# Residual of two attentions added by TensorE through float32 identity products

## What was changed

Before the projection TensorE multiplies each tile of `h` by the identity, in float32, into the bank that the projection then adds to. VectorE's addition is gone; for the two norms behind the attentions its statistics read PSUM. ScalarE copies each bank to `h` once the statistics of that bank's tiles are taken, and the normalised rows wait for this copy.

```diff
+            def residual_first(layer):
+                pe.wait_ge(h_biased, layer + 1)
+                pe.wait_ge(A[layer]["o_ready"], len(GROUPS))
+                for t in range(TILES):
+                    m = rows_of(t)
+                    mm(token_out(t), ident[0:m, 0:m], h[0:m, t, :], t % 2 == 0, False)
...
-                        last = mm(token_out(t), stat, w[:, part, at:at + EMBED], k == 0, k == len(passes) - 1)
+                        last = mm(token_out(t), stat, w[:, part, at:at + EMBED], False, k == len(passes) - 1)
...
                 turn_outputs(3)
+                residual_first(layer)
                 if layer == 0:
                     pe.wait_ge(att_lo_ready, 3)
                 rows_product(w, (2 * chunk, 2 * chunk + EMBED), s["ot_lo"], s["proj_done"])
...
+            def keep_residual(layer):
+                for k in range(3):
+                    act.wait_ge(stats_ready, TILES * (2 * layer + 1) + min(2 * k + 2, TILES))
+                    copy(bank_of(h, k), bank_sums(k)).then_inc(h_ready, 1)
...
             attention(0)
+            keep_residual(0)
             feature_hi(1)
...
             attention(1)
+            keep_residual(1)
             act.wait_ge(factor_ready, 1)
...
                 def tile_stats(t):
-                    dve.wait_ge(h_ready, 3 * stage + t // 2 + 1)
-                    dve.bn_stats(stats[:, t, :], h[:, t, :]).then_inc(stats_ready, 1)
+                    if stage % 2:
+                        m = rows_of(t)
+                        dve.wait_ge(A[stage // 2]["proj_done"], t // 2 + 1)
+                        dve.bn_stats(stats[0:m, t, :], token_out(t)).then_inc(stats_ready, 1)
+                    else:
+                        dve.wait_ge(h_ready, 3 * stage + t // 2 + 1)
+                        dve.bn_stats(stats[:, t, :], h[:, t, :]).then_inc(stats_ready, 1)
...
                     if stage == 3:
                         dve.wait_ge(late_in, 16)
+                        dve.wait_ge(h_ready, 3 * stage + t // 2 + 1)
...
                         dve.wait_ge(rstd_ready, len(PARTS) * stage + k + 1)
+                        if stage == 1:
+                            dve.wait_ge(h_ready, 3 * stage + k + 1)
...
-            def add_output(layer):
-                def add_bank(k):
-                    if k == 0:
-                        dve.wait_ge(h_biased, layer + 1)
-                    dve.wait_ge(A[layer]["proj_done"], k + 1)
-                    tt(bank_of(h, k), bank_sums(k), bank_of(h, k), add).then_inc(h_ready, 1)
-                return add_bank
+            def nothing_to_add(k):
+                pass
...
-            norm(1, add_output(0))
+            norm(1, nothing_to_add)
...
-            norm(3, add_output(1))
+            norm(3, nothing_to_add)
```

## What the kernel has to compute

```python
h = h + _L0_attn_ref(_layernorm(h, axis=-1), ...)      # ... ends in out @ w_proj + b_proj
h = h + _L0_ffn_ref(_layernorm(h, axis=-1), ...)
h = h + _L1_attn_ref(_layernorm(h, axis=-1), ...)      # ... ends in out @ w_proj + b_proj
h = h + _L1_ffn_ref(_layernorm(h, axis=-1), ...)       # x + out, with its own rms norm of x inside
```

## Baseline

| | before |
|---|---|
| median of 3 runs | 314.52 us (314.31 to 315.13) |
| profiled execution, its own time | 315.39 us |
| its span in the trace | 313.6 us |
| TensorE (PE) busy | 300.9 us, 96% |
| VectorE (DVE) busy | 233.4 us, 74% |
| ScalarE (ACT) busy | 142.7 us, 46% |
| GpSimd (POOL) busy | 119.0 us, 38% |
| chain that ended last, by engine | PE 64%, DVE 23%, ACT 5%, DMA 3%, issue 3%, POOL 1% |

### One profiled run, no edit

The page is one execution under the profiler, slowest core; times in us unless marked ns, Lnnn a source line. Parts: engine busy times, 40 slices in busy tenths (PEclk is TensorE's granted clock), DMA queues, the critical chain, the costliest instruction groups (busy, mean ns, idle before and its releaser), DMA issues.

```text
span 313.6 us, 6078 instructions
## 1 busy us (share of the span) xinstructions
PE 300.9 (96%) x2404; PEld 281.5 (90%) x2404; DVE 233.4 (74%) x491; ACT 142.7 (46%) x258; POOL 119.0 (38%) x135
## 2 busy tenths in 40 slices
PE   8989999989999999999899999889999999999995
PEld 8989988877999999997887798769999999999995
DVE  3678966786968797989835669657677877777784
ACT  5629922317233333322952232786254344535451
POOL 5061394834300838002645504000457546550200
PEclk9999999999999999999999999999999999999999
DMA  7999237002009070004047000014967777635101
GB/s 248 419 393 315 99 129 252 26 0 102 0 3 347 7 276 0 2 0 141 0 140 260 18 3 1 0 48 152 329 218 217 264 242 220 210 118 146 48 2 58
DMA packets 12268, 42.77 MB, mean 136 GB/s; under 512 B 1392, under 2 KB 2112, under 8 KB 11600
## 3 DMA queue, kind: packets, MB, share of 16 engines
q1 hardware_dynamic: 8704, 27.44, 25.6%
q0 software_dynamic: 3536, 14.95, 14.1%
HBM read 41.89 MB, written 0.49 MB: 135 GB/s over the span
## 4 chain that ended last, share of the span: by engine, by line
PE 64%; DVE 23%; ACT 5%; DMA 3%; issue 3%; POOL 1%; SPq 0%; DVEq 0%; ACTq 0%; POOLq 0%
PE ps L599 60%; DVE hid_lo L1211 5%; DVE prod L1647 4%; DVE hid L1211 4%; ACT hid_hi L1014 3%; DVE lin L1652 3%; DMA gate_bc<-values_by_rows 2%; PE ps L732 2%; DMA values_by_rows<-score_rows 1%; PE ps L763 1%; DVE hn L1253 1%; DVE stats L1223 1%; DVE hn L1211 1%; POOL rstd L459 1%; ACT gate_bc L1014 1%
## 5 line engine op out<-in xcount | busy, mean ns | idle before, releaser
L482 POOL TENSOR_TENSOR f<-f_raw,f 128x386 fp32r<-128x386 f32 (+2 forms) x76 | 76.3, 1032 | 88.3 <-DMA f<-in_ffn 42.0
L599 PE MATMUL ps<-x_hi,f 128*128 128x296 f32 x288 | 64.5, 305 | 2.9 <-ACT act L1159 1.8
L599 PE MATMUL ps<-x_rest,f 128*128 128x296 f32 x288 | 62.6, 298 | 0.0
L599 PE MATMUL ps<-f,hid_hi 128*128 128x192 f32 (+3 forms) x375 | 58.7, 290 | 0.6 <-DVE hid_lo L1211 0.6
L1211 DVE TENSOR_TENSOR hid_lo<-hid,hid_hi 128x592 fp32r<-128x592 f32 (+1 forms) x49 | 43.6, 894 | 16.2 <-ACT hid_hi L1014 15.3
L599 PEld LDWEIGHTS ps<-f,hid_hi 128*128 128x128 f32 (+1 forms) x375 | 49.3, 182 | 1.1 <-DVE hid_lo L1211 0.7
L599 PEld LDWEIGHTS ps<-x_hi,f 128*128 128x128 f32 x288 | 45.7, 189 | 4.5 <-issue 2.5
L599 PEld LDWEIGHTS ps<-x_rest,f 128*128 128x128 f32 x288 | 46.7, 188 | 0.0
L599 PE MATMUL ps<-x_lo,f 128*128 128x296 f32 x144 | 43.0, 299 | 0.0
L1112 ACT ACTIVATE hid<-ps,cl 128x296 f32<-128x296 f32 x48 | 24.3, 508 | 39.2 <-PE ps L599 32.3
L599 PE MATMUL ps<-f,hid_lo 128*128 128x192 f32 (+1 forms) x240 | 38.8, 265 | 0.0
(11 more groups left out here) (169 smaller groups left out, 520.3 us busy)
## 6 DMA issues: line engine op xcount, KB each, us to landing
f_raw<-in_ffn SPq DMA_DIRECT2D x8, 769.0 KB, 4.2
f<-in_ffn POOLq DMA_DIRECT2D x8, 769.0 KB, 4.6
f_raw<-in_ffn SPq DMA_DIRECT2D x4, 1344.0 KB, 6.2
f<-in_ffn POOLq DMA_DIRECT2D x4, 1344.0 KB, 7.5
gate_bc<-values_by_rows SPq DMA_DIRECT2D x14, 296.0 KB, 3.9
f_raw<-in_ffn SPq DMA_DIRECT2D x8, 288.0 KB, 4.6
f<-in_ffn POOLq DMA_DIRECT2D x8, 288.0 KB, 4.7
gate_bc<-values_by_rows SPq DMA_DIRECT2D x14, 148.0 KB, 4.7
```

What stands on the lines that cost most here:

```text
L482: last = pool.tensor_tensor(lo[:, at:to], raw[:, at:to], hi[:, at:to].bitcast(F32), ALU.subtract)
L599: return pe.matmul(o, lhs, rhs, start=start, stop=stop, skip_group_check=True)
```

## Measured

Run time went up by 0.73%.

| | before | changed |
|---|---|---|
| median (range, runs) | 314.58 us (314.31 to 316.06, 5) | 316.97 us (316.68 to 319.65, 5) |
| ratio, 95% interval | | 1.0073, 1.0042 to 1.0103 |
| profiled execution, its own time | 315.39 us | 319.65 us |
| its span in the trace | 313.6 us | 317.8 us |
| TensorE busy, instructions | 300.9 us, 2404 | 306.7 us, 2424 |

The kernel became 2.4 us slower. All ratios here leave out the slow runs, in which the granted clock was lower (318.03 us among those of the kernel before, and 319.87, 320.39 and 363.93 us among those of the kernel without the identity products), and they need not equal the quotient of two medians.

The account below looks back on a forecast made before the run. It took the chain from the last turned outputs through TensorE's projection, VectorE's statistics, GpSimd's power and the normalised rows as the bound, TensorE having almost no free time. 0.6 + 1.9 = 2.5 us gave 317.0 us, range 315.9 to 318.1.

Parts of the forecast that it names:

- The price of the five products: On TensorE ahead of the projection: five float32 identity products take 1.7 us, from filler products' 1.83 us less a tail.
- First attention: Norm behind the first attention: second bank 1.2 us later, VectorE's 0.56 us sum gone, power and rows start 0.6 us later.
- about 0.2: First attention, second bank: taken off the 1.7 us of products beside the 0.32 us wait, leaving 1.2 us; no reason given.
- Second attention: Norm behind the second attention: second bank about 1.5 us later, scaling of the first two tiles 1.9 us later.
- The step that failed: Second attention, ScalarE: third copy waits for last statistics ahead of the scaling, which starts 1.9 us later; all that follows waits.
- the other side: Both attentions: products only fill waits, ScalarE's order harmless, one 0.56 us sum leaves each chain: 313.4 us; faster by over 0.3%: 0.04.
- The sum: Both attentions' ends: 0.6 + 1.9 = 2.5 us, all on the chain, giving 317.0 us.

Follow-up runs that it names:

- the changed kernel's second profile: The changed kernel with no edit, timed and profiled once more beside the kernel before: 317.47 us, ratio 1.0073 (1.0039 to 1.0107).

## Afterwards

### Why the prediction was right in size and sign, and wrong in one cause

The main cause of the 2.4 us: TensorE is the busiest engine and had hardly a gap for the work moved to it. The five identity products hold it for 1.57 us at each attention's end, ahead of the projection, where everything behind waits, and only 0.34 us (first attention) and 0.12 us (second) of that fell into waits that it had before. With these products alone taken out (and the residual with them) the first norm was 1.23 us and the second 1.39 us shorter, 2.62 us together, and the kernel took 1.0017 times the time of the kernel before instead of 1.0073 times. VectorE's freed sums return only part (0.59 us in the first norm), and ScalarE's copy of the last tile, which stands ahead of the scaling of the first two, adds 0.47 us in the second.

Point by point:

- **The price of the five products, 1.7 us forecast, 1.57 us measured.** By four passes of 192 columns through the array at 2.4 GHz, the number of passes that the Trainium skill has for true float32 (FP8 and Floating Point Precision, TensorE Precision Notes), the estimate is 0.32 us for one; the trace's 1.57 / 5 = 0.31 us agrees.
- **First attention, +0.6 us forecast, +0.64 us measured.** The second bank was expected 1.2 us later and came 1.23 us later (5.02 against 3.79 us after the turned outputs began). Two sizes cancelled in this: the products cost 0.13 us less than forecast, and beside the wait of 0.32 us the forecast took off "about 0.2" that no row shows; what was filled is 1.57 - 1.23 = 0.34 us. VectorE's sum of 0.56 us no longer stood ahead of the statistics; without the products the norm was 0.59 us shorter than before the change. ScalarE's copies held nothing.
- **Second attention, +1.9 us forecast, +1.83 us measured.** The second bank was expected 1.5 us later and came 1.44 us later (VectorE turned to it 5.02 us after the turned outputs began, against 3.58). The scaling was expected 1.9 us later and came 1.86 us later. That it came so near is in part luck, as three sizes on the way offset each other: the third tile's statistics came 0.81 us later for 0.9; the last tile's statistics followed them after 2.09 us for 1.85, as the last sum's going gave 0.06 us (2.15 to 2.09) and not 0.3; and the scaling began 0.61 us after these (195.91 to 196.52) for 0.7.
- **The step that failed** is the one that made ScalarE's order the cause of those 1.9 us ("Then comes a dearer thing ... The transposes, the features and all that follows wait for it"). The wait is there, and it ends last: the scaling began 0.22 us after the copy that it stands behind. But the forecast's own figures make it worth 1.0 us (1.9 less the 0.9 by which the statistics move), and a second limit lies right under it, which the forecast does not name: the eight float32 filler products that stand on TensorE between the projection and the turned rows. They take 2.60 us wherever they begin, and the identity products push them back by 1.45 us. With the copy of the last tile put behind the scaling, the scaling started 1.00 us earlier and the features came only 0.47 us earlier, since TensorE was in its filler until the row was turned. Only with half the filler as well did the other 0.52 us come back (the features at 9.93 us after the turned outputs, against 10.45). So of the 1.83 us, 1.36 us are there whatever ScalarE's order, through the products on TensorE, and 0.47 us are the order's.
- **The same oversight is in the other side.** The forecast's strongest case for a faster kernel (the products free, the order harmless) gave VectorE's sum 0.56 us at each attention. With the products gone and the copy moved, the first norm gained 0.59 us and the second 0.10 us, as its first row was again turned when the filler ended (6.31 against 6.36 us).
- **The sum, 2.5 us forecast, 2.39 us between the medians.** The norms give 0.64 + 1.83 = 2.47 us. The scaling does end last in the changed kernel, by 0.43 us over the filler, so the second norm grows by what the forecast said. But the forecast puts both terms on the chain to the end, and the traces do not bear that out. Behind the second norm, at VectorE's first product that waits for gate rows (`hid`), the changed kernel's second profile is only 0.47 us later than the kernel before (36.34 against 35.87 us after the turned outputs), although its norm is 1.84 us longer, and its span is 1.5 us longer, not 2.5 (these two profiled executions lie 0.6 us below and 0.8 us above the medians of their kernels). So the traces do not show that the sum reaches the end, and its agreement with the medians may in part be luck.

What stays open is the stretch behind the second norm. In the kernel before, the gate rows' write to memory of 3.61 us and their read of 5.24 us hold that product at 221.84 us. The write took 3.4 to 3.7 us in the profiles of three kernels (before, without the products, without them and with the copy moved) and 1.9 to 2.1 us in the five other profiles. It is not a matter of the second norm's length: with the change in the first attention alone, the second norm is as before and the write took 2.1 us. Nor does its start tell: begun at 212.47 us it took 3.4 us, begun at 212.56 us 2.1 us. One profile of each kernel does not show whether the change shortens this write or whether it varies from run to run.

### What to carry to other kernels

Work moved from an engine at 74% to one at 96% of the span cost here its full length less the small waits that it filled (1.57 us less 0.34 and 0.12), and gave back at most what the giver's instruction was worth there (0.59 us for a sum of 0.56 us). When a wait grows, look for the limit just under it before giving it the whole loss: filler work that ended 0.02 us ahead of the row before the change was as much a limit as the row. A copy that waits for the last tile belongs behind the work for the first tiles in an engine that keeps its order; here that was worth 0.47 us. And a total that comes out right does not show that each of its terms reached the end: follow a shift to the next instruction that waits for something else.

### What the runs showed of the hardware

- VectorE's statistics cost the same from PSUM as from SBUF: 0.63 us for two tiles of 128x192 against 0.62 us. So reading the banks directly cost VectorE nothing that these rows show.
- A float32 product appears as two records: the ten products of the two attentions raise the count from 2404 to 2424. Ten records of 192 columns held TensorE for 1.57 us, and the first weight load of the projection followed with no wait.
- ScalarE ran its copies and scalings in program order: the scaling of tile 0, whose factor was there at about 195.5 us (194.60 + 0.88), began at 196.52 us behind the copy of the last tile (196.30 us). The Trainium skill has ScalarE's queue as strictly first in, first out (TensorE: Matmul & The Clock Gate, table at the head), and the trace agrees.
- Halving the filler ahead of the turned rows, from 2.60 to 1.28 us of weight loads, left the granted clock in its highest tenth in every slice of that profile.
- A write of the same 37 KB of gate rows to memory took from 1.9 to 3.7 us in the eight profiles; no run shows what decides it.
